# New written instruction orders, rings numbered by their own engine's order, and 119 instead of 262 zero products in an eight-core transformer kernel

### Which function is being tuned?

```python
mod = jax.nn.silu(time_emb) @ Wmod + bmod
sh1, sc1, sh2, sc2, sh3, sc3 = jnp.split(mod, 6, axis=-1)
h = _ln(x, ln1_w, ln1_b) * (1 + sc1[:, None, :]) + sh1[:, None, :]
qkv = h @ Wqkv + bqkv
q, k, v = jnp.split(qkv, 3, axis=-1)
x = x + _attn(q, k, v) @ Wos + bos
h = _ln(x, ln2_w, ln2_b) * (1 + sc2[:, None, :]) + sh2[:, None, :]
x = x + _attn(h @ Wq + bq, context @ Wk + bk, context @ Wv + bv) @ Woc + boc
h = _ln(x, ln3_w, ln3_b) * (1 + sc3[:, None, :]) + sh3[:, None, :]
x = x + jax.nn.gelu(h @ W1 + b1, approximate=False) @ W2 + b2
```

### Which lines change?

All four written orders are replaced. Every name of work stays, its position and its banks change; in the new orders the first-token and second-token tiles interleave differently. TensorE's text holds 80 entries of zero products with 262 products before and 47 entries with 119 after; the entries of before are mostly on banks 6 and 7, those of after on banks 0 to 5. The eight zero products at the start stay. The rings get numbers of their own: the slot of the probabilities follows ScalarE's order of E, the slot of the turned block ScalarE's order of T, and the slot of the negated maximum VectorE's order of M; the waits that guard a slot follow the same numbering.

```diff
 PE_TEXT = """
-Z606 qa000 Z601 ka001 ka012 xa003 ya004 qa105 ya010 ka101 xa102 ka113 qa015 Sa0041 ya100 ya112 qa113 va011 Sa2045
-xa113 Z602 va111 xa014 va000 Ta003 Ta102 Z613 Ta204 Z601 va100 Ta305 Sa4032 Wa004 Z603 Ra000 Ta404 Wa103 Sa0151 Oa00
-Ra100 Ta503 Sa6024 Oa10 Ta010 Ta115 Nb001 Z703 Wa203 Sa2115 Ra202 Ta603 Wa010 Ta704 Oa20 Ta212 Sa4110 Ta315 Z704
-Ra014 Z703 Sa6102 Wa301 Kb103 Ta415 Ta514 Ra301 Oa01 Wa110 Ta614 Oa30 Ta712 Wa211 Ra110 Kb005 Ra211 Vb104 Wa312 Oa11
...
-Tg703 Wg005 Tg404 Z601 Tg500 Z601 Hh0152 Z605 Wg201 Wg304 qh010 Rg003 Z602 Sh0125 Sh2114 Og00 Z701 Th010 Z705 Th113
-Th212 Hh0015 Th314 Z702 Wh113 Wh212 Wh314 qh001 Wh015 Z703 Rh010 Z701 Sh2042 Sh0035 Z704 Oh01 Th201 Th300 Kk004
-Th002 Vk003 Wh201 Wh300 Th105 Z606 Wh001 Hi0120 Wh105 Z604 Rh003 fi015 Oh00 fi111 Z705 Hi0002 Oi01 Oi11 Oi21 fi003
...
+qa010 ka011 qa002 ka003 xa014 va005 ya010 va011 xa004 ya002 qa113 qa104 va115 Sa0001 Sa0132 xa114 ka110 Ta011 Sa2043
+Ta100 xa105 Ta001 ka102 Sa2105 Ta111 ya102 Ta204 ya115 Wa011 Wa003 va102 Ta313 Nb000 Ta304 Ta211 Z501 Sa4052 Ra003
+Z002 Sa4101 Wa104 Wa112 Ta504 Ta410 Kb101 Sa6032 Ta515 Ta404 Sa6110 Oa00 Kb005 Ra102 Wa204 Wa210 Ta705 Ra201 Ta604
+Ra212 Oa10 Ra113 Ta610 Ta715 Wa304 Ra011 zb000 Wa315 Ra304 Oa01 Oa20 Oa30 Ra311 Oa11 Oa21 zb105 Oa31 Vb004 Z304 Hb0032
...
+Z001 Sg4102 Og00 Tg211 Sg6134 Tg315 Wg010 Tg512 Tg714 Tg411 Hh0003 Wg115 Tg611 qh000 Wg213 Z201 Wg312 Sh2041 Z001
+Rg010 Sh0035 Z204 Og01 Th202 Th300 Z105 Th101 Hh0143 Wh202 Th005 Z003 qh010 Wh104 Z302 Sh0131 Wh305 Sh2102 Wh004 Z503
+Rh005 Th114 Th311 Oh00 Z202 Th012 Wh315 Wh114 Th213 Z104 Hi0010 Z402 Wh214 Wh015 Z302 Rh013 fi002 Oh01 fi104 Z503 Oi00
...
 """
 ACT_TEXT = """
-c6 xa00 ya00 c7 ya01 c8 xa10 Ea10 Ea00 c10 ya11 c11 va01 ya10 Ea20 c12 xa11 va11 c13 va00 Ta00 Ea30 Ta10 Ta20 xa01
-va10 c14 Ta30 Ea40 c15 Ra00 Ta40 Ea50 c16 Ra10 Ea01 Ea11 Ta50 Ta01 Ta11 Ea60 c17 Ea70 Ra20 Ea21 Ta70 Ea31 Ta21 Nb00
...
+c6 xa01 c7 va00 c8 ya01 xa00 va01 ya00 c10 va11 Ea00 Ea10 Ea01 c11 Ta01 xa11 c12 Ta10 Ea11 Ta00 c13 c14 Ea20 Ea31 Ta11
+xa10 ya10 Ea30 c15 Ta20 Ea21 ya11 va10 Ta31 c16 Ta21 Ta30 Nb00 c17 c18 Ea50 Ra00 Ea41 Ea51 Ta50 Ea40 Ta41 c19 Ta51 c20
...
 """
 DVE_TEXT = """
-qa00 ka00 ka01 xa00 ya00 qa10 Ya00 ya01 ka10 Ya01 xa10 ka11 Ma10 Ma00 qa01 ya11 qa11 ya10 Ma20 va01 Ya10 xa11 Ya11
-m0.1 xa01 Ma30 va00 Ta00 x1 Ta10 Ta20 va10 Ma40 Da00 Ta30 Ma50 va11 Ra00 Da10 Ta40 Ma01 Ma11 Ra10 x2 Ma60 Ma70 Ta50
...
+qa01 ka01 x1 xa01 qa00 ya01 ka00 xa00 va00 Ya01 ya00 va01 qa11 Ya00 qa10 Ma00 Ma10 Ma01 xa11 m0.1 ka11 va11 Ma11 Ta01
+Ma20 Ta10 xa10 Ta00 ka10 Ma31 Ma30 ya10 Ma21 Ta11 ya11 Ya10 x2 Da00 Ta20 Da01 Ya11 va10 Ta31 Nb00 Ta21 Ma50 Ta30 Ma51
...
 """
 POOL_TEXT = """
-c6 Xa00 c7 c8 Xa10 m0.1 c10 c11 c12 c13 g1 Xa11 x3 Xa01 c14 c15 c16 c17 m1.0 c18 c19 c20 Pb00 c21 m1.1 c25 c26 Pb01
-c27 Xb00 m1.2 Xb10 g2 c28 Xb01 Xb11 c29 c30 c31 Pc00 c32 c33 c34 c35 Pc01 c36 c37 c38 Pd00 c39 c40 Pd01 c41 c42 c43
...
+Xa01 c6 c7 Xa00 m0.1 c8 c10 c11 x3 Xa11 c12 c13 Xa10 c14 c15 c16 c17 c18 c19 m1.0 c20 c21 m1.1 m1.2 c25 Pb00 c26 Pb01
+c27 c28 c29 Xb00 Xb10 Xb01 c30 Xb11 c31 c32 c33 g1 c34 Pc00 c35 Pc01 g2 c36 c37 c38 Pd00 c39 Pd01 c40 c41 c42 c43 m2.0
...
 """
@@ -253,8 +251,12 @@
 POWERS = positions(POOL_ORDER, "P", [x.format("P") for x in FIRST_NORMS])
 QUERIES_TURNED = positions(POOL_ORDER, "X")
 
-UNITS = {x: n for n, x in enumerate([x for x, _ in PE_ORDER if x[0] == "T"])}
-UNIT_NAMES = list(UNITS)
+EXP_UNITS = [x for x in ACT_ORDER if x[0] == "E"]
+TURNED_UNITS = [x for x in ACT_ORDER if x[0] == "T"]
+MAX_UNITS = [x for x in DVE_ORDER if x[0] == "M"]
+PROBS_AT = {x[1:]: n for n, x in enumerate(EXP_UNITS)}
+TURNED_AT = {x[1:]: n for n, x in enumerate(TURNED_UNITS)}
+MAX_AT = {x[1:]: n for n, x in enumerate(MAX_UNITS)}
 ROTATIONS = [x for x in DVE_ORDER if x[0] in "qkK" and x[1] in "ab" and is_group(x)]
 
 
@@ -549,8 +551,14 @@
         def place_names(st):
             return [name_of("p", st, q, tok) for q in range(2) for tok in range(TT if st.kind == "self" else 1)]
 
-        def unit_index(st, u, tok):
-            return UNITS[name_of("T", st, u, tok)]
+        def probs_index(st, u, tok):
+            return PROBS_AT[name_of("E", st, u, tok)[1:]]
+
+        def turned_index(st, u, tok):
+            return TURNED_AT[name_of("T", st, u, tok)[1:]]
+
+        def max_index(st, u, tok):
+            return MAX_AT[name_of("M", st, u, tok)[1:]]
 
         def rotation(name):
 
@@ -559,7 +567,7 @@
 
         def weighed(n):
 
-            _, st, u, tok = parsed(UNIT_NAMES[n])
+            _, st, u, tok = parsed(TURNED_UNITS[n])
             return name_of("W", st, u if st.kind == "cross" else u // 2, tok)
 
         def slot_of(c):
@@ -812,7 +820,7 @@
                 name = name_of("T", st, u, tok)
                 wait_taken(pe, *scores_at(st, u, tok))
                 wait_bank(name)
-                ring = UNITS[name] % PROBS
+                ring = probs_index(st, u, tok) % PROBS
                 for i in range(4):
                     n = P if st.kind == "self" else M
                     last = nc.tensor.transpose(bank(name)[0:n, i * P:(i + 1) * P], probs[:, ring, i * n:(i + 1) * n],
@@ -840,7 +848,7 @@
                 for x in range(4):
                     h = head_of(st, j, x)
                     u, at = place_of_head(st, j, x)
-                    ring = unit_index(st, u, tok) % TURNED
+                    ring = turned_index(st, u, tok) % TURNED
                     if st.kind == "cross":
                         last = product(o[:, x], [turned[0:M, ring, p, at * P:(at + 1) * P] for p in range(2)],
                                        [values_c[st.big][0:M, p, h, 0:e] for p in range(2)], True, True)
@@ -1056,25 +1064,26 @@
 
             def exponentials(st, u, tok):
 
-                n = unit_index(st, u, tok)
+                n, m = probs_index(st, u, tok), max_index(st, u, tok)
                 name, k = scores_at(st, u, tok)
                 if n >= PROBS:
-                    act.wait_ge(product_made, made(UNIT_NAMES[n - PROBS]))
+                    act.wait_ge(product_made, made("T" + EXP_UNITS[n - PROBS][1:]))
                 act.wait_ge(max_made, MAXIMA[name_of("M", st, u, tok)])
                 w = st.width
                 for r in range(st.per):
                     last = nc.scalar.activation(probs[:, n % PROBS, r * w:(r + 1) * w],
                                                 bank(name, k)[:, r * w:(r + 1) * w], ACT.Exp,
-                                                bias=neg_max[:, n % 4, r:r + 1], scale=1.0)
+                                                bias=neg_max[:, m % 4, r:r + 1], scale=1.0)
                 last.then_inc(bank_taken[bank_of(name, k)], 1)
 
             def high_turned(st, u, tok):
                 name = name_of("T", st, u, tok)
-                if UNITS[name] >= TURNED:
-                    act.wait_ge(product_made, made(weighed(UNITS[name] - TURNED)))
+                ring = turned_index(st, u, tok)
+                if ring >= TURNED:
+                    act.wait_ge(product_made, made(weighed(ring - TURNED)))
                 act.wait_ge(product_made, made(name))
                 n = P if st.kind == "self" else M
-                nc.scalar.copy(turned[0:n, UNITS[name] % TURNED, HI], bank(name)[0:n]).then_inc(turned_high, 1)
+                nc.scalar.copy(turned[0:n, ring % TURNED, HI], bank(name)[0:n]).then_inc(turned_high, 1)
 
             def high_heads(st, m, tok):
                 name = name_of("R", st, m, tok)
@@ -1341,10 +1350,10 @@
                     .then_inc(bank_taken[bank_of(name)], 1)
 
             def maxima(st, u, tok):
-                n = unit_index(st, u, tok)
+                n = max_index(st, u, tok)
                 name, k = scores_at(st, u, tok)
                 if n >= 4:
-                    _, old, old_u, old_tok = parsed(UNIT_NAMES[n - 4])
+                    _, old, old_u, old_tok = parsed(MAX_UNITS[n - 4])
                     wait_taken(dve, *scores_at(old, old_u, old_tok))
                 dve.wait_ge(product_made, made(name, k))
                 s = bank(name, k)[:, 0:st.per * st.width].rearrange("p (r w) -> p r w", r=st.per)
@@ -1354,7 +1363,7 @@
                 name = name_of("T", st, u, tok)
                 dve.wait_ge(turned_high, TURNED_HIGH[name])
                 n = P if st.kind == "self" else M
-                at = UNITS[name] % TURNED
+                at = turned_index(st, u, tok) % TURNED
                 low(turned[0:n, at, LO], bank(name)[0:n], turned[0:n, at, HI]).then_inc(bank_taken[bank_of(name)], 1)
 
             def divide_heads(st, j, tok):
```

More of the change, by code:

```diff
@@ L100 @@
 PE_TEXT = """
-Z606 qa000 Z601 ka001 ka012 xa003 ya004 qa105 ya010 ka101 xa102 ka113 qa015 Sa0041 ya100 ya112 qa113 va011 Sa2045
-xa113 Z602 va111 xa014 va000 Ta003 Ta102 Z613 Ta204 Z601 va100 Ta305 Sa4032 Wa004 Z603 Ra000 Ta404 Wa103 Sa0151 Oa00
-Ra100 Ta503 Sa6024 Oa10 Ta010 Ta115 Nb001 Z703 Wa203 Sa2115 Ra202 Ta603 Wa010 Ta704 Oa20 Ta212 Sa4110 Ta315 Z704
```

(57 more changed lines are left out.)

35 lines of the change are left out of this document (23 added, 12 removed).

### What does the profiler show before the change?

How to read it: one execution, slowest core, us unless ns; L and a number is a source line. 1 busy time by engine, 2 the same in 40 slices (tenths; PEclk the granted TensorE clock), 3 DMA queues, 4 the chain that set the end, 5 groups by cost and what they waited for, 6 DMA issues and landing times.

```text
span 404.4 us, 11561 instructions; the slowest of 8 cores (400.9 to 404.4 us)
## 1 busy us (share of the span) xinstructions
PE 366.3 (91%) x4364; PEld 264.7 (65%) x4364; DVE 312.5 (77%) x744; ACT 294.0 (73%) x729; POOL 173.8 (43%) x132
## 2 busy tenths in 40 slices
...
GB/s 148 307 260 113 192 218 64 156 106 66 299 106 190 203 131 165 153 220 120 2 1 2 3 53 110 208 51 2 2 106 2 2 2 1 3 2 2 2 2 26
DMA packets 11782, 38.43 MB, mean 95 GB/s; under 512 B 1303, under 2 KB 2768, under 8 KB 11728
## 3 DMA queue, kind: packets, MB, share of 16 engines
...
## 4 chain that ended last, share of the span: by engine, by line
PE 42%; DVE 19%; ACT 13%; POOL 12%; issue 7%; DMA 4%; SPq 2%; ACTq 0%; DVEq 0%; POOLq 0%
PE bank L585 9%; PE bank L587 7%; PE bank L586 7%; PE bank L818 5%; DVE turned L1159 5%; PE bank L665 5%; DMA staging<-in_w 4%; POOL ff_w L1532 4%; DVE neg_max L1351 4%; ACT probs L1066 4%; POOL self_w L1532 3%; POOL cross_w L1532 2%; PE bank L787 2%; PE bank L862 2%; PE bank L804 2%
## 5 line engine op out<-in xcount | busy, mean ns | idle before, releaser
L1066 ACT ACTIVATE probs<-bank,neg_max 128x256 f32<-128x256 f32 (+1 forms) x256 | 83.4, 414 | 14.3 <-DVE neg_max L1351 13.5
L1554 POOL TENSOR_TENSOR rstd<-var_eps,minus_half 128x1 f32<-128x1 f32 x24 | 13.2, 551 | 144.7 <-DVE var_eps L1171 142.8
L665 PE MATMUL bank<-zeros 128*128 128x512 f16 x270 | 73.5, 389 | 0.0
L1159 DVE TENSOR_TENSOR turned<-bank,turned 128x512 f16<-128x512 f32 (+1 forms) x96 | 63.9, 681 | 5.9 <-ACT turned L1077 5.5
L1351 DVE TENSOR_REDUCE neg_max<-bank 128x2 f32<-128x512 f32 (+1 forms) x96 | 57.0, 612 | 6.5 <-PE bank L804 2.2
L1077 ACT CAST turned<-bank 128x512 f16<-128x512 f32 (+1 forms) x96 | 54.6, 592 | 7.3 <-PE bank L818 6.8
L818 PE MATMUL bank<-ident,probs 128*128 128x128 f32 (+1 forms) x384 | 55.6, 278 | 1.9 <-ACT probs L1066 1.6
L1532 POOL TENSOR_TENSOR self_w<-staging,self_w 128x1024 f16<-128x1024 f32 x18 | 38.3, 2130 | 27.8 <-ACT self_w L934 27.3
L1532 POOL TENSOR_TENSOR cross_w<-staging,cross_w 128x1024 f16<-128x1024 f32 (+1 forms) x21 | 43.8, 2085 | 10.6 <-ACT cross_w L934 8.1
L818 PEld LDWEIGHTS bank<-ident,probs 128*128 128x128 f32 (+1 forms) x384 | 42.3, 143 | 8.9 <-ACT probs L1066 5.6
L1532 POOL TENSOR_TENSOR ff_w<-staging,ff_w 128x1024 f16<-128x1024 f32 x18 | 38.3, 2130 | 15.6 <-ACT ff_w L934 14.4
(11 more groups left out here) (207 smaller groups left out, 1108.6 us busy)
## 6 DMA issues: line engine op xcount, KB each, us to landing
...
```

The lines of the kernel that those rows point to most:

```text
L665: nc.tensor.matmul(banks[b][:], zeros[:, 0:P], zeros[:], start=True, stop=True)
L1066: last = nc.scalar.activation(probs[:, n % PROBS, r * w:(r + 1) * w], bank(name, k)[:, r * w:(r + 1) * w], ACT.Exp, bias=neg_max[:, n % 4, ...
L1159: return nc.vector.tensor_tensor(o, src, high, ALU.subtract)
```

### What were the times without the change?

| | |
|---|---|
| time, median of 3 runs | 407.12 us (406.19 to 408.39) |
| span of the profiled execution, slowest core | 404.4 us |
| spans of the eight cores | 400.9 to 404.4 us |
| mean granted TensorE clock, all cores | 0.999 to 1.000 |
| TensorE matmul busy | 366.3 us (91%) |
| TensorE weight load busy | 264.7 us (65%) |
| VectorE busy | 312.5 us (77%) |
| ScalarE busy | 294.0 us (73%) |
| GpSimd busy | 173.8 us (43%) |
| instructions | 11561 |

### What was expected?

The prediction took TensorE to set the pace, but not alone, with stages as short dependent chains. It summed 407.1 - 3 (filler) - 3.5 (interleaving) = 400.6 us, range 391 to 410 us.

### Did it help?

The kernel now needs 8.2% less time.

The kernel took 373.79 us (median of 4, 372.86 to 375.42) against 407.38 us before: a ratio of 0.9184 [0.9156, 0.9212], 33.6 us faster. Times in this document are medians of all executions; the ratios leave out the few slow executions, in which one die's cores ran at a lower granted clock.

What follows compares the result with a forecast made beforehand.

Steps and rivals of the forecast that it cites:

- TensorE sets the pace, but not alone.: Whole kernel: TensorE busy 36 to 38 of every 40 us between 40 and 360 us, 42% of the chain of waits.
- Most of the filler that is taken out stood in gaps and turns into waiting; 3 us come from its removal.: TensorE's zero products: 31 us of filler shed, mostly becoming plain waiting; at most 10 us gained, a third taken, 3 us.
- The 18.2 us of zero products on the chain of waits: Zero products on 4.5% of the 404.4 us chain; 119/262 of them would leave 8.3 us.
- Rings by the filling engine's order and a better interleaving of the two token tiles save a tenth of VectorE's 36 us on the chain, 3.5 us.: VectorE's maxima and splits, 4.2% and 4.6% of the chain: slots no longer held back, better interleaving may save 3.5 us.
- The new order does not move the waits for weights.: Waits for weights on GpSimd and the DMA: some stages' ends may shift into them, and the new order leaves them unmoved.
- The way to slower: Last 120 us: TensorE idles more, clock falls, 20 us of span adds 8 us to 407 us; chance of slower 0.20.

### Why was the prediction right in direction and wrong in size?

**The main cause.** The change made the kernel 33.6 us faster (407.4 to 373.8 us) because the new order of the four engines puts real products of the other token tile where TensorE had run zero products (the filler) or stood idle. TensorE's time without real products, its time not busy plus 0.216 us for each zero product, fell from 96.4 to 59.4 us, while its time with real products stayed (308.0 and 311.6 us). That the order does it is shown by undoing parts. With the new orders up to the sixth stage and the old ones behind it, the second to fifth stages had the length of the changed kernel within 0.1 us, the six old-order stages together took 158.1 us as against 157.1 us before, and the whole took 391.0 us. What sequence, banks and each engine's own text add by themselves was not separated. The other two parts of the change save nothing alone: the old order with 119 instead of 262 zero products took 410.5 us (ratio 1.0073), with the new rings 408.7 us (ratio 1.004).

**"TensorE sets the pace, but not alone."** Right, and too timid. The prediction had worked out 58 us of filler, the page before has TensorE not busy for 38 us, and it didn't add the two. Their sum, 96 us, is the room that a better order can use at most; the change took 37 us of it. In the second to sixth stages the room was 23.7 us and the change left 4.1 us, and they got 17.7 us shorter.

**Most of the filler that is taken out stood in gaps and turns into waiting; 3 us come from its removal.** The first half was right: with the filler thinned in the old order, 31 us of it went, time not busy rose from 38.1 to 58.7 us, and no time was gained. The 3 us were wrong. The removal alone costs 0.7%, since in the last six stages, 6.5 us longer, the mean granted clock fell to 0.93. The 18.2 us of zero products on the chain of waits were no price: with all filler removed from the old order, the second to sixth stages became 2.6 us longer, not shorter. Where a zero product on the chain goes, the wait behind it takes its place: filler and idle time in these stages were 23.7 us with the filler and 24.2 us without.

**Rings by the filling engine's order and a better interleaving of the two token tiles save a tenth of VectorE's 36 us on the chain, 3.5 us.** This is the term that failed: it was sized at 3.5 us, and the new orders, the only part of the change that saved time by what was run, are worth nearly all of the 33.6 us. The name was right and the base was wrong: the maxima and splits that it was a tenth of hold 34 us of the chain after the change as against 36 us, VectorE's busy time is the same (312.5 and 313.7 us), and its share of the chain rose from 19% to 24%. The rings gave nothing in the old order (408.7 us). The new order saved no time of the engine on which the chain waits; it hid that time behind another engine's work. What it can save is bounded by the idle time and filler of the engine that sets the pace, here the 96 us of TensorE.

**The new order does not move the waits for weights.** Wrong as stated: GpSimd's share of the chain fell from 12% to 3%. It mattered little all the same. With GpSimd's subtraction replaced by a memset in the old order its share fell to 2% and the kernel took 400.7 us against 407.5 us, so that work was worth 6.9 us there. Whether it is worth as much inside the change was not measured.

**The way to slower: with less filler the granted clock falls from its 2.4 to its 1.2 GHz level, 415 us.** It hardly happened in the changed kernel, whose cores show a mean clock of 0.995 to 1.000, but the mechanism is real. The changed kernel without its last 119 zero products took 394.8 us; its last six stages were 22.3 us longer, of 22.8 us in the whole span, at 0.73 of the clock. In the second to sixth stages the same kernel kept the full clock with no filler and took 140.1 us against 140.2 us. So the new order needs less filler since it leaves fewer gaps, and it keeps it where gaps remain: 106 of the 119 written ones stand in the text of the last six stages. The Trainium skill, page "TensorE: Matmul & The Clock Gate", section "A second HAM failure mode: psum-queue depth-cycling", tells of a kernel in which frequent small idle times between groups of matmuls make the clock swing between its two levels; the trace agrees: without filler no wait of TensorE in the last six stages was longer than 1.7 us, and the clock went up and down between the levels there, 0.73 in the mean.
